# One head in four transposed by VectorE in squares of 32 and by DMAs, not by TensorE

## The diff under test

In each group of four heads (16 tiles) the first head's four tiles are no longer transposed by TensorE. VectorE reads the probabilities in SBUF and transposes each tile in squares of 32 into a slot of `pt` named `squares`. SyncE then issues 16 DMAs (`place`), each of 32 partitions by 2 KB, which bring the 32-row blocks to their partitions in another slot, `placed`, and `weigh` reads that slot for the first head. The other 12 tiles of the group go through TensorE as before; ScalarE copies 8 of them in layer 0 and 9 in layer 1, VectorE 4 and 3 (before: 8 and 8 of 16 in layer 0; in layer 1 ScalarE two tiles in three). `placed` is overwritten only when the group before has been multiplied, `squares` only when the DMAs of the group before have landed. The side tasks are put at other steps and banks, and in layer 0 two of the four value tasks move into the graph before, with a second slot for the values. Uses of a loop index `i` that is always absent are dropped. The lags are unchanged.

```diff
-ACT_COPIES = (lambda n: n % 2 == 0, lambda n: n % 3 != 2)
+def turner(layer, n):
+    m = n % GT - T
+    if m < 0:
+        return "squares"
+    return "act" if (m % 3 != 2 if layer == 0 else m % 4 != 3) else "dve"
+TURNED = {way: [[n for n in range(STEPS) if turner(layer, n) == way] for layer in range(2)]
+          for way in ("act", "dve", "squares")}
+BY_PE = [n for n in range(STEPS) if n % GT >= T]
+SQ = P // 4
+SQUARES, PLACED = 4, 5
+def pt_slot(g, grp, j):
+    return (0 if j == 1 else j) + (g.group_slot(grp) if j == 1 else 0)
...
+        squares = pt[:, SQUARES].rearrange("p c (t b q) -> p c t b q", t=T, q=SQ)
+        placed = pt[:, PLACED].rearrange("p a (t c q) -> p a t c q", t=T, q=SQ)
...
+            def place(g, grp):
+                sp.wait_ge(squared, g.count(G * T, T * (grp + 1)))
+                wait(sp, weighed, g.count(G * T, T * grp))
+                for b in range(4):
+                    for a in range(4):
+                        sp.dma_start(pt[b * SQ:(b + 1) * SQ, PLACED, a, :], pt[a * SQ:(a + 1) * SQ, SQUARES, b, :]
+                                     ).then_inc(at_place[b], 16)
...
                 if first and done.exists():
                     store_x(done)
                 if g.exists():
+                    place(g, 0)
                     if first:
                         load_x(g)
                     stack(g, 2)
+                    place(g, 1)
                 if g.next().exists():
                     stack(g.next(), 0)
+                if g.exists():
+                    place(g, 2)
...
+                    elif at and at[1] in tiles_of["squares"]:
+                        of, n = at
+                        grp, t = n // GT, n % T
+                        dve.wait_ge(probs_done, of.count(STEPS, n + 1))
+                        if t == 0:
+                            for b in range(4):
+                                wait(dve, at_place[b], of.count(G * 64, grp * 64))
+                        nc.vector.transpose(squares[:, :, t].rearrange("p b c q -> p c b q"),
+                                            probs[:, n % 4, :].rearrange("p (c b k) -> p c b k", c=T, k=SQ)
+                                            ).then_inc(squared, 1)
...
+                    for b in range(4):
+                        pe.wait_ge(at_place[b], g.count(G * 64, (grp + 1) * 64))
...
+                    by = placed[:, :, :, c, :].rearrange("p a t q -> p t a q") if j == 0 else pt[:, pt_slot(g, grp, j), c, :]
...
-                    if at:
+                    if at and at[1] in BY_PE:
```

More of the change, by code:

```diff
@@ L60, with __init__ @@
 LAG_COPY, LAG_OUT, LAG_NORM = 26, 29, 31
-ACT_COPIES = (lambda n: n % 2 == 0, lambda n: n % 3 != 2)
+def turner(layer, n):
[10 more added lines that the diff above has]
+    return (0 if j == 1 else j) + (g.group_slot(grp) if j == 1 else 0)
 class Graph:
-    def __init__(self, c, i=None):
-        self.c, self.i = c, i
+    def __init__(self, c):
+        self.c = c
     def next(self):
-        return Graph(self.c + 1, self.i)
+        return Graph(self.c + 1)
     def prev(self):
-        return Graph(self.c - 1, self.i)
+        return Graph(self.c - 1)
     def exists(self):
-        return self.i is not None or 0 <= self.c < B
+        return 0 <= self.c < B
     def slot(self):
         return self.c % 2
-    def number(self):
-        return self.c if self.i is None else self.i * 2 + self.c
     def count(self, per_graph, more):
-        c = self.c * per_graph + more
-        assert self.i is None or c > 0, "a wait on zero"
-        return c if self.i is None else self.i * (2 * per_graph) + c
+        return self.c * per_graph + more
     def slot_count(self, by):
-        c = by * (self.c // 2 + 1)
-        return c if self.i is None else self.i * by + c
+        return by * (self.c // 2 + 1)
     def group_slot(self, g):
@@ L102, in group_count @@
     def group_count(self, g, by, back=0):
-        c = by * ((G * self.c + g - back) // 2 + 1)
-        return c if self.i is None else self.i * (G * by) + c
+        return by * ((G * self.c + g - back) // 2 + 1)
 def wait(eng, sem, value):
-    if not isinstance(value, int) or value > 0:
+    if value > 0:
         eng.wait_ge(sem, value)
@@ L128, in add @@
         tasks.append((steps, kind, k, off, bank))
[L130 to L138, removed]
-    if layer == 0:
-        add("qk", 5, 0, 1, 18, (2, 0, 4, 0, 3))
-        add("turn_h", 0, 1, 0, 23, (1,))
[L142 to L164, removed]
@@ new lines, in side_tasks @@
+    if layer == 0:
+        add("qk", 3, 0, 0, 0, (3, 3, 3))
+        add("value", 2, 0, 1, 3, (3, 2, 2, 2))
+        add("value", 3, 0, 0, 10, (3, 3, 3))
+        add("turn_out", 2, -1, 1, 13, (1,))
+        add("qk", 4, 0, 2, 14, (3, 3, 3))
+        add("qk", 5, 0, 0, 17, (4, 5))
+        add("turn_h", 0, 1, 1, 19, (1,))
+        add("turn_h", 1, 1, 0, 21, (1,))
+        add("turn_h", 2, 1, 1, 23, (1,))
+        add("turn_h", 3, 1, 0, 25, (1,))
+        add("qk", 0, 1, 0, 28, (5, 0, 4))
+        add("turn_out", 0, 0, 1, 29, (1,))
+        add("value", 0, 1, 2, 31, (3, 3, 3))
+        add("qk", 1, 1, 0, 34, (5, 0, 4))
+        add("value", 1, 1, 1, 38, (3, 0, 3, 0, 3))
+        add("qk", 2, 1, 2, 44, (3, 2, 2, 2))
+        add("turn_out", 1, 0, 0, 45, (1,))
+    else:
+        add("qk", 3, 0, 0, 0, (3, 3, 3))
+        add("value", 0, 0, 1, 4, (5, 4))
+        add("value", 1, 0, 0, 6, (5, 0, 4))
+        add("value", 2, 0, 1, 10, (4, 5))
+        add("value", 3, 0, 0, 12, (3, 3, 3))
+        add("turn_out", 2, -1, 2, 13, (1,))
+        add("qk", 4, 0, 1, 15, (5, 0, 4))
+        add("turn_a", 0, -1, 2, 16, (1,))
+        add("qk", 5, 0, 0, 18, (5, 0, 4))
+        add("turn_a", 1, -1, 2, 19, (1,))
+        add("turn_a", 2, -1, 1, 20, (1,))
+        add("turn_a", 3, -1, 2, 22, (1,))
+        add("turn_h", 0, 1, 0, 23, (1,))
+        add("turn_h", 1, 1, 1, 24, (1,))
+        add("turn_h", 2, 1, 0, 26, (1,))
+        add("project", 0, -1, 2, 26, (4, 5))
+        add("turn_h", 3, 1, 1, 28, (1,))
+        add("turn_out", 0, 0, 0, 29, (1,))
+        add("project", 1, -1, 2, 30, (5, 4))
+        add("qk", 0, 1, 0, 32, (4, 5))
+        add("qk", 1, 1, 1, 34, (4, 0, 5))
+        add("project", 2, -1, 0, 38, (5, 0, 4))
+        add("qk", 2, 1, 1, 42, (3, 2, 2, 2))
+        add("turn_out", 1, 0, 0, 45, (1,))
+        add("project", 3, -1, 2, 46, (5, 4))
@@ L175, in layer_pass @@
     side = side_tasks(layer)
-    ahead = sum(kind == "qk" and off == 1 for _, kind, _, off, _ in side)
+    ahead = [(kind, k) for _, kind, k, off, _ in side if off == 1 and (kind == "value" or kind == "qk" and k > 1)]
+    V_SLOTS = 2 if first else 1
     stats_steps = (4, 5, 6, 7)
@@ L188, in layer_pass, with among @@
     CONSTS_IN = 4 if first else 2
[L189 to L195, removed]
+    def among(tiles, n):
+        return n // STEPS * len(tiles) + sum(m < n % STEPS for m in tiles)
+    tiles_of = {way: both[layer] for way, both in TURNED.items()}
     ctx = ExitStack()
@@ L216, in layer_pass @@
         qk_stack = sb("qk_stack", [SPLIT_ROWS, 2, 2, GH, N], F32R)
-        v_sb = sb("v_sb", [P, T, D])
+        v_sb = sb("v_sb", [P, V_SLOTS, T, D])
         masked = sb("masked", [P, 4, N])
@@ L263, in layer_pass @@
         act_copied, dve_copied, weighed = (sem(n) for n in ("act_copied", "dve_copied", "weighed"))
+        squared, at_place = sem("squared"), [sem(f"at_place{b}") for b in range(4)]
         out_copied, rsum_done = sem("out_copied"), sem("rsum_done")
@@ L287, in bank_free @@
                 _, kind0, k0, off, bank = side[at % len(side)]
-                before = Graph(job + off + at // len(side), graph.i)
+                before = Graph(job + off + at // len(side))
                 if bank == bank_of(kind, k) and before.exists():
@@ L301, in tasks_at @@
             for steps, kind, k, off, _ in side:
-                of = Graph(graph.c + off, graph.i)
+                of = Graph(graph.c + off)
                 if of.exists() and (step in steps if which is None else step == steps[which]):
@@ L320, in free_slot, with turned_out_of @@
         def free_slot(eng, graph, u):
-            wait(eng, weighed, graph.count(G * T, T * ((u - PT_SLOTS) // GH + 1)))
+            grp, j = u // GH, u % GH
+            wait(eng, weighed, graph.count(G * T, T * (grp - 1 if j == 1 else grp)))
+        def turned_out_of(eng, graph, n):
+            if n % STEPS in BY_PE:
+                wait(eng, turned, graph.count(len(BY_PE), among(BY_PE, n + 1)))
+            else:
+                wait(eng, squared, graph.count(G * T, among(tiles_of["squares"], n + 1)))
         def walk(eng, head, job):
@@ L338, in load_adj @@
                 wait(sp, masked_done, g.prev().count(STEPS, 0))
-                sp.dma_start(bias[:, g.slot()], adj[g.number()].rearrange("(t p) n -> p t n", p=P)
+                sp.dma_start(bias[:, g.slot()], adj[g.c].rearrange("(t p) n -> p t n", p=P)
                              ).then_inc(adj_loaded[g.slot()], 16)
```

(70 more changed lines are left out.)

## The computation

```python
def attention(x, adj, ...):                      # x: (16, 512, 384), adj: (16, 512, 512)
    h = jnp.maximum(_layernorm(x), 0.0)
    q, k, v = heads(h @ Wq), heads(h @ Wk), heads(h @ Wv)      # 12 heads x 32
    scores = einsum('bhqd,bhkd->bhqk', q, k) * scale + bias    # 512 x 512 a head
    p = softmax(scores)
    out = einsum('bhqk,bhkd->bhqd', p, v)
# layer 0: bias = beta * adj, and -9e15 where adj is 0; x = x + out
# layer 1: bias = 2 * adj; a row whose scores are all 0 gives 0; x = x + out @ Wo.T + bo
```

## The kernel as it stood

| what | value |
|---|---|
| time, median of 3 (lowest to highest) | 2507.57 us (2505.73 to 2507.87) |
| the profiled execution, its span | 2507.85 us, 2506.1 us |
| TensorE (PE) busy | 2355.8 us, 94% |
| VectorE (DVE) busy | 1928.7 us, 77% |
| ScalarE (ACT) busy | 1984.1 us, 79% |
| GpSimd (POOL) busy | 1566.1 us, 62% |
| DMA, the SyncE queue | 264.87 MB, 40.2% of 16 engines |
| chain that ended last | PE 45%, ACT 2%, POOL 2%; the rest 1% or less each |

### Its profile

The page is one execution under the profiler, slowest core; times in us unless marked ns, Lnnn a source line. Parts: engine busy times, 40 slices in busy tenths (PEclk is TensorE's granted clock), DMA queues, the critical chain, the costliest instruction groups (busy, mean ns, idle before and its releaser), DMA issues.

```text
span 2506.1 us, 52578 instructions
## 1 busy us (share of the span) xinstructions
PE 2355.8 (94%) x15168; PEld 1678.5 (67%) x15168; DVE 1928.7 (77%) x4968; ACT 1984.1 (79%) x4648; POOL 1566.1 (62%) x2014
## 2 busy tenths in 40 slices
PE   6999999999999999999599999999999999999998
PEld 5666666666666666665466777667777677676775
DVE  4887787788777778877477878778787787777776
ACT  5888888888888888887477877878788787788875
POOL 5233443333344343331389888899888888889887
PEclk9999999999999999999799999999999999999999
DMA  5444344445334434432533434334343343523432
GB/s 153 106 114 103 100 129 124 114 106 131 106 99 109 131 106 124 113 88 66 166 94 70 112 106 131 94 79 115 106 131 89 75 125 106 131 76 83 129 77 64
DMA packets 168810, 268.24 MB, mean 107 GB/s; under 512 B 26192, under 2 KB 78416, under 8 KB 168528
## 3 DMA queue, kind: packets, MB, share of 16 engines
q1 hardware_dynamic: 168528, 264.87, 40.2%
HBM read 88.61 MB, written 25.17 MB: 45 GB/s over the span
## 4 chain that ended last, share of the span: by engine, by line
PE 45%; ACT 2%; POOL 2%; issue 1%; DVE 0%; SPq 0%; DMA 0%; ACTq 0%; DVEq 0%; POOLq 0%
PE m_ps L820 15%; PE t_ps L921 14%; PE o_ps L875 7%; PE s_ps L904 6%; ACT probs L617 1%; POOL halves L499 1%; POOL halves L494 1%; PE m_ps L858 1%; PE m_ps L836 1%; ACT pt L605 1%; PE m_ps L831 1%; SPq L371 0%; ACT h L536 0%; POOL x L476 0%; DMA x_next<-between_dram 0%
## 5 line engine op out<-in xcount | busy, mean ns | idle before, releaser
L804 DVE CUSTOM_DVE_ANT_0 masked<-s_ps,bias 128x512 f32<-128x512 f32 x1536 | 1049.5, 687 | 294.8 <-PE s_ps L904 256.6
L617 ACT ACTIVATE probs<-masked,neg_max 128x512 f32<-128x512 f32 x1536 | 1106.3, 721 | 196.6 <-DVE neg_max L804 177.0
L921 PEld LDWEIGHTS t_ps<-ident,probs 128*128 128x128 f32 x6144 | 717.2, 141 | 572.0 <-ACT probs L617 439.4
L921 PE MATMUL t_ps<-ident,probs 128*128 128x128 f32 x6144 | 961.5, 279 | 89.5 <-ACT probs L617 70.7
L605 ACT ACTIVATE pt<-t_ps 128x512 f32<-128x512 f32 x896 | 533.1, 595 | 238.2 <-PE t_ps L921 224.2
L904 PE MATMUL s_ps<-qk_stack 96*128 96x512 f32 x1536 | 667.7, 435 | 16.8 <-DVE neg_max L804 10.3
L494 POOL TENSOR_TENSOR halves<-masked 128x256 f32<-128x256 f32 x768 | 549.3, 735 | 108.4 <-DVE neg_max L804 89.6
L499 POOL TENSOR_TENSOR halves<-halves 128x512 f32<-128x512 f32 (+2 forms) x576 | 476.9, 828 | 45.2
L786 DVE COPY pt<-t_ps 128x512 f32<-128x512 f32 x640 | 438.7, 685 | 69.7 <-PE t_ps L921 66.0
L875 PE MATMUL o_ps<-pt,v_sb 128*32 128x512 f32 x3072 | 409.5, 607 | 1.7 <-issue 1.7
L485 POOL TENSOR_TENSOR x<-x,update 128x512 f32<-128x512 f32 x48 | 61.4, 1280 | 558.5 <-DVE update L755 558.5
(11 more groups left out here) (76 smaller groups left out, 2906.3 us busy)
## 6 DMA issues: line engine op xcount, KB each, us to landing
qk_stack<-qk_parts SPq DMA_DIRECT2D x1152, 128.0 KB, 2.3
bias<-in_adj_dram SPq DMA_DIRECT2D x32, 1024.0 KB, 8.0
x_next<-in_x_dram SPq DMA_DIRECT2D x64, 192.0 KB, 3.3
x<-in_x_dram SPq DMA_DIRECT2D x64, 192.0 KB, 2.9
between_dram<-x SPq DMA_DIRECT2D x64, 192.0 KB, 2.1
x_next<-between_dram SPq DMA_DIRECT2D x64, 192.0 KB, 3.4
x<-between_dram SPq DMA_DIRECT2D x64, 192.0 KB, 3.1
out_dram<-x SPq DMA_DIRECT2D x64, 192.0 KB, 3.6
```

Source lines behind the costliest of these rows:

```text
L617: nc.scalar.activation(probs[:, n % 4, :], masked[:, n % 4, :], ACT.Exp, bias=neg_max[:, g.slot(), u, t:t + 1], scale=-1.0, accum_out=sums ...
L804: nc.vector.tensor_tensor_reduce(out=masked[:, n % 4, :], in0=s_ps[:, n % 2, :], in1=bias[:, g.slot(), t, :], scale=negate, scalar=BIG, op ...
L921: last = nc.tensor.transpose(t_ps[:, n % T_BANKS, c * P:(c + 1) * P], probs[:, n % 4, c * P:(c + 1) * P], ident[:])
```

## On the chip

The edit cost 8.8% of the run time.

The changed kernel takes 2726.82 us, median of 4 runs (2724.66 to 2732.27), against 2507.72 us for the kernel before on the same chip (2505.73 to 2509.19): ratio 1.0876, 95% interval 1.0863 to 1.0889. It is slower by 219 us.

What follows compares the result with a forecast made beforehand. The prediction took TensorE to bound both layers, with GpSimd next in layer 1. From 2507.6 us it took 75 for layer 1 and about 10 for layer 0: about 2425 us, range 2340 to 2525.

Steps and rivals of the forecast that it cites:

- TensorE's wait there: Layer 0, first group's placing behind the store: TensorE would stand some 6 to 8 us a graph for the placed head.
- two steps of 1.4: Layer 0: the time between the store's start, about step 17, and TensorE's need of the placed head at step 19.
- The step: Layer 0: the store of the graph before begins about step 17, 25 us after the adjacency load opening the graph.
- Sixteen issues: Layer 0, SyncE's queue: sixteen placing DMAs at 0.43 to 0.64 us each take 7 to 10 us.
- the worst case: Issuing and landing slower, later two groups late; layer 0 loses 6 us a graph, layer 1 gains 2: 2570 us.
- a gain of 4.7 us a graph, bounded by GpSimd: Layer 1: GpSimd, busy 89%, allows at most 11%; about 6% expected, 4.7 us a graph, 75 us in all.
- The 7.5 us a graph that the transposes were to give back: TensorE, both layers: 12 of 48 tiles leave it at 0.63 us each; 240 us over 32 graphs, the gain's ceiling.
- VectorE's transpose costs about what its copy costs: VectorE: a transpose was taken at the copy's 0.69 us.
- the prediction's 3.4 us more a graph: Layer 1: VectorE does 21 operations instead of 16, going from 79% to about 85% of the old time.

## Afterwards

### Why the prediction was wrong

**The main cause.** The prediction was a gain, 2425 us within 2340 to 2525; the kernel went from 2507.72 to 2726.82 us. The change needs 48 more DMAs a graph, 16 for each group of four heads, and SyncE issues all DMAs one after the other in program order at about 0.63 us each: 10 us a group, 30 us of a graph of 72. The placed heads come late, TensorE and VectorE both stand until they land, and in layer 0 TensorE stood 13.6 us of each graph so. Without the placing DMAs (the squares are weighed where VectorE left them) the kernel takes 2452.34 us. With the same bytes in a quarter of the issues, and the first placing of layer 0 issued ahead of the store of the graph before, it takes 2456.05 us. So nearly the whole loss lies in the number of issues and in their order; what is left of the placing then costs 4 us (7 when each is taken against the kernel before as timed beside it).

In us a graph, from the steps done in a stretch inside each layer (the first and last graphs of a layer are not in it):

| kernel | layer 0 | layer 1 |
|---|---|---|
| before | 72.1 | 78.7 |
| new places of the side tasks alone, TensorE transposing every tile | 68.8 | 78.5 |
| and VectorE transposing one head in four, no placing DMAs | 71.4 | 75.0 |
| and the placing DMAs: the changed kernel | 84.9 | 80.1 |

**Layer 0: the wait was named, its price was too low.** The prediction saw that the first group's placing stands behind the store of the graph before, and priced TensorE's wait there at 6 to 8 us a graph (its own terms, 8.8 to 12 us of issuing less two steps of 1.4, make 6 to 9). The wait measured 10.7 us on average over ten graphs. The step was right: TensorE had started 17 or 18 of the graph's score tiles when the store began, and 17 was forecast. Two terms behind it were not. Sixteen issues, put at 7 to 10 us, took 10.1 to 10.3, and landing was no term: TensorE went on 1.7 to 1.8 us after the last issue. The third group's placing, left to the worst case, cost another wait of 2.7 us on average. It also goes ahead of the next graph's loads: the adjacency was issued 1.4 us ahead of the second group's row stacks in one traced graph, 6.7 us ahead in the kernel before, and GpSimd stood 16.4 us until it landed. The store began at step 17 or 18 all the same, so no run shows that this cost time. Moving the first placing ahead of the store gave 2566.86 us, 160 us less than the changed kernel, so standing behind the store is most of the loss.

**Layer 1 was priced without its queue.** The prediction gave layer 1 a gain of 4.7 us a graph, bounded by GpSimd, and counted no wait for a placing there. TensorE stood 56.7 us in 900 us, 5.0 us a graph, for placings, and the placing turned a gain of 3.7 us (75.0 against 78.7) into a loss of 1.4. So the size of the gain was about right, and the missing term was SyncE's queue. The sum would have had to count, for each of the three groups, when SyncE reaches its placing and when TensorE needs it. The prediction did that for the first group of layer 0 and left the others to its worst case.

**That worst case** was 2570 us: issues and landing slower than the rows showed, later groups late too, layer 0 losing 6 us a graph and layer 1 gaining 2. Its direction and its late groups came true, but not its reason: the issues were no slower than the 0.64 us of its own rows. Layer 0 lost 12.8 us, more than twice as much.

**The 7.5 us a graph that the transposes were to give back, 240 us in all, were wrong.** The prediction set them against the wait in layer 0. It took busy time divided by count, 0.63 us a tile, as the time TensorE loses by a tile. TensorE's instructions overlap in that view: in layer 0 of the kernel before, a tile's four transposes and the next score read

```profile
720.00 0.60 PE L921 MATMUL t_ps<-ident,probs 128*128 128x128 f32 x4
720.36 0.48 PE L904 MATMUL s_ps<-qk_stack 96*128 96x512 f32 x1
```

From start to start the tile takes 0.36 us, 4.3 us a graph or 138 us for the 384 tiles. Even that did not come out. With TensorE doing all transposes again but the new places of the side tasks kept, the kernel takes 2465.97 us, so the swap (VectorE for TensorE on one head in four) without its DMAs is worth 14 us (17 by the kernel before as timed beside each): 3.5 us a graph gained in layer 1, 2.6 us lost in layer 0. In layer 0 TensorE's waits for the probabilities ahead of the transposes rose from 8.0 to 39.3 us in 840 us, and its granted clock fell from 1.00 to 0.98. As an estimate from that, 2% of 71.4 us, the clock took 1.4 of the 2.6 us. Why the probabilities come later, whether by VectorE doing four transposes in a row at each group's start or otherwise, was not tested.

**What the prediction left out altogether** is the new places of the side tasks, with the second slot for the values, which gain 40 us by themselves, nearly all in layer 0 (68.8 against 72.1 us a graph). The account of the 219 us: 40 gained by the side tasks, 14 by the swap, 274 lost by the placing (2726.82 - 2452.34).

**What was right:** VectorE's transpose costs about what its copy costs (0.703 against 0.683 us), and VectorE did not become the limit: in layer 0 of the changed kernel it was busy 560 of 840 us. (In layer 1 the prediction's 3.4 us more a graph make 83% of the old time, not its 85%; nothing hung on it.)

### What to carry to other kernels

Cost a DMA by the queue that issues it as well as by its bytes: count the issues, take the measured time of one, and follow the in-order queue through one period to see when each transfer can start and when it is needed. Small transfers that lie behind an unrelated wait in that queue inherit the wait, and a later round's issues delay the next round's loads. When the sum has one late round, price the others too. A busy time per instruction is a price only if it is read from start to start, and it comes back only if the engine is not then waiting for another.

### What the runs showed of the hardware

An issue on SyncE's queue lasted 0.591 us in the median for a DMA of 64 KB (32 partitions by 2 KB) and 0.592 us for one of 256 KB (32 partitions by 8 KB), at four times the bytes; landing took 2.0 and 4.3 us in the median, from the start of the issue. The changed kernel's placing DMAs (duration in ns and time to landing in us, each as lowest/median/highest):

```profile
L410 SPq DMA_DIRECT2D pt<-pt x1536: 507/591/2118, 50.1 to 2697.3; - x192
DMA to landing us min/median/max: 1.9/2.0/6.2
```

and the same bytes in a quarter of the DMAs:

```profile
L410 SPq DMA_DIRECT2D pt<-pt x384: 507/592/1659, 51.6 to 2492.5; - x192
DMA to landing us min/median/max: 3.1/4.3/10.8
```

The Trainium skill, "DMA: Bandwidth & Descriptors", section "Issuing engines are not separate DMA queues", says that the sequencer's time to initiate a DMA "is usually small relative to the DMA itself". Here it was 0.59 us of the 2.0, and sixteen in a row, 10.1 us, were the larger part of the wait, so for a row of such small DMAs the measurement decides against it.

TensorE pays again after it has stood. The stretches of the changed kernel around one wait of 12.19 us for a placing:

```profile
core 0: us, PE busy (x) PEld busy (x) DVE busy (x) ACT busy (x) POOL busy (x), PEclk, DMA share, GB/s
725.40:737.60 12.20, 0.04 (x1) 0.00 (x1) 0.43 (x3) 1.99 (x4) 1.29 (x2) 0.62 0.48 129
737.60:741.00 3.40, 3.37 (x13) 1.26 (x13) 2.39 (x6) 1.31 (x3) 2.14 (x3) 0.50 0.71 229
741.00:746.00 5.00, 5.00 (x34) 2.46 (x34) 4.75 (x12) 4.00 (x10) 4.83 (x5) 0.90 0.86 198
746.00:752.00 6.00, 4.91 (x32) 2.76 (x30) 3.69 (x11) 5.36 (x14) 1.17 (x1) 1.00 0.61 142
```

The granted clock (PEclk) was 0.50, that is 1.2 GHz, in the 3.4 us after the wait, 0.90 in the 5 us behind them, and then 1.00 (2.4 GHz); eight weighing matmuls took 1.94 us in the first stretch and 1.06 us later. The Trainium skill, "TensorE: Matmul & The Clock Gate", section "What's actually happening", says that activity releases the throttle; the trace agrees, with the clock at 0.50 after TensorE had stood and back at 1.00 in the stretch from 746 us, when it had been busy since 737.6.

The same fall stands behind a shorter wait too. In layer 0 of the kernel without placing DMAs, TensorE waited 1.16 us for the probabilities of one tile, after 0.36 us for those of the tile before, and then ran at 0.53:

```profile
719.50:722.13 2.63, 1.11 (x7) 0.58 (x6) 1.60 (x6) 2.59 (x8) 0.00 (x0) 1.00 0.02 6
722.13:725.40 3.27, 3.27 (x10) 2.64 (x11) 1.16 (x3) 2.10 (x5) 0.00 (x0) 0.53 0.00 0
```

The projections' matmuls of 128 by 512 took 0.63 to 0.78 us there and 0.39 to 0.48 us from 727.1 us on.
